# Six plain row pairs instead of eight in a masked graph-attention layer, with operands made in the first phase

## The edit

Only the first 4 row pairs share a load of all 8 banks ("tall"), row pairs 4 and 5 are plain with the load layout of the fast ones, and row pairs 6 to 31 are fast. In the first phase VectorE takes the logits straight from x (max(x, mean) times a2, summed), GpSimd corrects them for the mean and scales them and makes the scale and shift of g, ScalarE makes g at once from x, two of three masks (Tanh instead of Sigmoid), and for the 12 column pairs of 6 of the 16 quads the operands t_all are made there too. The 20 other column pairs follow from the end of the tall stage on, one per load, two per load in the fast stage. The 7 products of a fast row pair rotate over the 8 banks, the last two loads of the kernel are taken product by product, and the last row pair is finished in four pieces and stored in two. Loads of x are issued from SyncE. The core of the diff:

```diff
-CLASSIC_CHUNKS = 2
+TALL_PAIRS = 4
+PLAIN_PAIRS = 6
 GROUPS = 8
 GROUP_PAIRS = 4
+EARLY_QUADS = (2, 4, 6, 8, 10, 12)
...
 PRODUCTS = ((M_3, PLANE_A11, T_3), (M_6, PLANE_A21, T_6), (M_7, PLANE_A22, T_7), (M_5, PLANE_S1, None),
-            (M_4, PLANE_S2, T_4), (M_1, PLANE_S3, T_1), (M_2, PLANE_S4, None))
+            (M_1, PLANE_S3, T_1), (M_2, PLANE_S4, None), (M_4, PLANE_S2, T_4))
 WITH_DEN = (M_3, M_5, M_6, M_7)
...
     def by_act(n):
-        return n >= CLASSIC and (n - CLASSIC) % GROUPS in ACT_GROUPS
+        if n < TALL:
+            return n % 3 != 1
+        if n < FIRST_FAST:
+            return n % 2 == 1
+        return (n - FIRST_FAST) % GROUPS in ACT_GROUPS
...
+    def halves_of(n):
+
+        return ((0, 2, 4, 3, 5)[n % 5],) if n < FIRST_FAST else (2 * (n % SLOTS), 2 * (n % SLOTS) + 1)
...
+            def store_row(pair, a, count):
+                sp.wait_ge(out_ready, count)
+                sp.dma_start(out_tiles[:, 2 * pair + a, :], rows[:, pair % 4, a, :]).then_inc(out_stored[pair % 4], 16)
...
+            def logits(quad):
+                half = quad % 2
+                own = slice(quad * QUAD, quad * QUAD + QUAD)
+                pool.wait_ge(a2_sum_ready, 1)
+                pool.tensor_scalar(mean_part[:, half, :], neg_mean[:, half, :], a2_sum[:, 0:1], None, ALU.mult)\
+                    .then_inc(mean_part_ready, 1)
+                pool.wait_ge(mean_part_ready, quad + 1)
+                pool.wait_ge(v_part_ready, quad * QUAD + QUAD)
+                pool.tensor_tensor(v_sum[:, half, :], v_part[:, half, :], mean_part[:, half, :], ALU.add).then_inc(v_sum_ready, 1)
+                pool.wait_ge(v_sum_ready, quad + 1)
+                if quad >= 2:
+                    pool.wait_ge(e_ready, quad - 1)
+                pool.tensor_tensor(v[:, half, :], v_sum[:, half, :], rstd[:, own], ALU.mult).then_inc(v_ready, 1)
+
+            def scales(quad):
+                half = quad % 2
+                own = slice(quad * QUAD, quad * QUAD + QUAD)
+                pool.wait_ge(e_ready, quad + 1)
+                pool.tensor_tensor(g_scale[:, own], rstd[:, own], e_all[:, own], ALU.mult).then_inc(scales_ready, 1)
+                pool.tensor_tensor(g_shift[:, own], shift[:, own], e_all[:, own], ALU.mult).then_inc(scales_ready, 1)
+                if quad >= 2:
+                    pool.wait_ge(g_ready, g_count(quad - 2))
+                pool.tensor_copy(g_quad[:, half, :, F], e_all[:, own]).then_inc(scales_ready, 1)
...
+            def logit_parts(quad):
+
+                half = quad % 2
+                dve.wait_ge(mean_var_done, quad * QUAD + QUAD)
+                if quad >= 2:
+                    dve.wait_ge(v_sum_ready, quad - 1)
+                for t in range(QUAD):
+                    if quad >= 1:
+                        dve.wait_ge(v_part_ready, quad * QUAD - QUAD + t + 1)
+                    dve.scalar_tensor_tensor(out=v_dump[:, t, :], in0=x_tile(quad * QUAD + t), scalar=mean_var[:, half, t, 0:1],
+                                             in1=a2, op0=ALU.max, op1=ALU.mult, accum_out=v_part[:, half, t:t + 1])\
+                       .then_inc(v_part_ready, 1)
...
+            def sum_quad(quad):
+                index = EARLY_QUADS.index(quad)
+                tiles = g_quad[:, quad % 2, :, 0:F].rearrange("p (b t) (h c) -> p b t h c", b=2, h=2)
+                dve.wait_ge(g_made, quad * QUAD + QUAD)
+                if index == 0:
+                    dve.wait_ge(a2_in_psum, 1)
+                else:
+                    dve.wait_ge(t_ready, index)
+                dve.tensor_tensor(t_quad[:, :, T_4:T_6, :], tiles[:, :, 0, :, :], tiles[:, :, 1, :, :], ALU.subtract)
+                dve.tensor_tensor(t_quad[:, :, T_6:T_1, :], tiles[:, :, :, 0, :], tiles[:, :, :, 1, :], ALU.add)
+                dve.tensor_tensor(t_quad[:, :, T_1, :], tiles[:, :, 0, 0, :], tiles[:, :, 1, 1, :], ALU.add)\
+                   .then_inc(t_sums_done, 1)
+
+            def low_quad(quad):
+                dve.wait_ge(t_hi_ready, EARLY_QUADS.index(quad) + 1)
+                pairs = slice(2 * quad, 2 * quad + 2)
+                dve.tensor_tensor(t_low(pairs), t_quad[:, :, :, :], t_high(pairs), ALU.subtract).then_inc(t_ready, 1)
...
+                if piece == 3:
+                    dve.wait_ge(evacuated, COUNT * index + 7)
+                    dve.tensor_tensor(m(M_4), m(M_1), m(M_4), ALU.subtract).then_inc(finished, 1)
+                    done(18)
+                    add_rows(0, M_4, 1, 0, finished)
+                    done(19)
+                    add_rows(0, M_4, 1, 1, out_ready)
...
-                if quad + 1 < QUADS:
+            logit_parts(1)
+            for quad in range(QUADS):
+                if quad >= 1 and quad + 1 < QUADS:
                     statistics(quad + 1)
-                logits(quad)
-                make_mask(2 * quad)
-                make_mask(2 * quad + 1)
...
+                    logit_parts(quad + 1)
                 low_parts(quad)
-
-            dve.wait_ge(e_ready, QUADS)
-            dve.wait_ge(rstd_ready, QUADS)
-            dve.wait_ge(shift_ready, QUADS)
-            dve.tensor_tensor(g_scale[:, :], rstd[:, :], e_all[:, :], ALU.mult).then_inc(scales_ready, 1)
-            dve.tensor_tensor(g_shift[:, :], shift[:, :], e_all[:, :], ALU.mult).then_inc(scales_ready, 1)
...
+            following = 0
+            for n in range(TALL, LOADS):
+                group = (n - TALL) % GROUPS
+                pair = TALL_PAIRS + (n - TALL) // GROUPS
+                step = n - TALL
                 if not by_act(n):
                     make_mask(n)
-                sum_planes(n)
-                group = (n - CLASSIC) % GROUPS
-                pair = CLASSIC_PAIRS + (n - CLASSIC) // GROUPS
-                if group == 1 and pair == CLASSIC_PAIRS:
-                    finish_classic(1)
-                if pair > CLASSIC_PAIRS and group in (1, 2, 3):
+                if n >= FIRST_FAST:
+                    sum_planes(n)
+                if step == 0:
+                    finish_plain(0)
+                    exponent_differences()
+                    dve.wait_ge(r_squared_ready, 1)
+                    dve.tensor_scalar(too_long[:, :], r_squared[:, :], R_MAX * R_MAX, None, ALU.is_gt).then_inc(too_long_ready, 1)
+                if step in (2, 4, 6):
+                    finish_plain(step // 2)
+                for _ in range(2 if n >= FIRST_FAST else 1):
+                    if following < len(late):
+                        sum_pair(following)
+                        if following >= 1:
+                            low_pair(following - 1)
+                        following += 1
+                        if following == len(late):
+                            low_pair(following - 1)
+                            exponent_columns(1)
+                        elif late[following] == COLUMNS[1]:
+                            exponent_columns(0)
+                if group == 0 and TALL_PAIRS < pair <= PLAIN_PAIRS:
+                    finish_plain(pair - 1)
+                if pair > PLAIN_PAIRS and group in (1, 2, 3):
                     finish_pair(pair - 1, group - 1)
-            for piece in range(3):
+            finish_pair(PAIRS - 1, 0)
...
+            def weight_sums():
+                act.wait_ge(a2_ready, 1)
+                nc.scalar.activation(h_rows[:, 1, 0, :], a2, ACT.Square, accum_out=norm2[:, 0:1])\
+                    .then_inc(norm2_ready, 1)
+                nc.scalar.activation(h_rows[:, 1, 1, :], a2, ACT.Copy, accum_out=a2_sum[:, 0:1])\
+                    .then_inc(a2_sum_ready, 1)
...
+            def make_quad(quad):
                 half = quad % 2
-                act.wait_ge(shift_ready, quad + 1)
+                own = slice(quad * QUAD, quad * QUAD + QUAD)
+                act.wait_ge(scales_ready, 3 * quad + 3)
+                if quad >= 2:
+                    act.wait_ge(g_ready, g_count(quad - 2))
+                if quad - 2 in EARLY_QUADS:
+                    act.wait_ge(t_sums_done, EARLY_QUADS.index(quad - 2) + 1)
                 for t in range(QUAD):
                     at = quad * QUAD + t
-                    nc.scalar.activation(h1[:, half, t, 0:F], x_tile(at), ACT.Relu, bias=shift[:, at:at + 1],
-                                         scale=rstd[:, at:at + 1]).then_inc(h_ready, 1)
-                act.wait_ge(exp_bias_ready, 1)
-                act.wait_ge(v_ready, quad * QUAD + QUAD)
-                nc.scalar.activation(e_all[:, quad * QUAD:quad * QUAD + QUAD], v[:, half, :], ACT.Exp, bias=exp_bias[:, 0:1])\
-                    .then_inc(e_ready, 1)
-                act.wait_ge(ones_ready, 1)
-                act.wait_ge(e_ready, quad + 1)
-                act.wait_ge(h_ready, quad * QUAD + QUAD)
-                for t in range(QUAD):
-                    at = quad * QUAD + t
-                    nc.scalar.activation(g[:, 0, at, 0:C], h1[:, half, t, 0:C], ACT.Copy, scale=e_all[:, at:at + 1])\
```

(145 more changed lines are left out.)

478 lines of the change are left out of this document (269 added, 209 removed).

## The program it belongs to

```python
h = jnp.maximum(_layernorm(x, axis=-1), 0.0)        # x: 8192 x 256, f32
s1 = h @ W1.T + b1                                  # 128 hidden columns
s2 = h @ W2.T
u = s1 @ w + bw[0]
v = s2 @ w
raw_att = u[:, None] + v[None, :]
att = jax.nn.softmax(jnp.where(adj > 0, raw_att, NEG_BIG), axis=1)   # adj: 8192 x 8192, int32
prop = att @ h
adj_mask = (jnp.sum(adj, axis=1) > 0)[:, None]
prop = adj_mask * prop + (1.0 - adj_mask) * h
out = x + (0.5 * prop + 0.5 * h)
```

## Baseline

| what | value |
|---|---|
| median of 3 runs | 862.01 us |
| the profiled execution: its own time | 860.09 us |
| the profiled execution: its span in the trace | 858.6 us |
| PE / PEld busy | 831.6 us (97%) / 722.2 us (84%) |
| VectorE (DVE) busy | 654.5 us (76%) |
| ScalarE (ACT) busy | 410.3 us (48%) |
| GpSimd (POOL) busy | 49.1 us (6%) |
| mean DMA rate, adjacency and x in, rows out | 343 GB/s, 294.90 MB |
| share of the chain of waits: PE / DMA / DVE / ACT | 58% / 23% / 12% / 5% |

### Profiler output for the unedited kernel

One profiled execution on the slowest core, in us unless ns is written; L12 is line 12 of the kernel. 1 busy time (PEld: TensorE's weight loads), 2 busy tenths in 40 slices (PEclk: granted clock), 3 DMA queues, 4 the chain that ended last, 5 costly groups with the idle time before them and its releaser, 6 DMA issues.

```text
span 858.6 us, 18204 instructions
## 1 busy us (share of the span) xinstructions
PE 831.6 (97%) x7448; PEld 722.2 (84%) x7448; DVE 654.5 (76%) x1709; ACT 410.3 (48%) x571; POOL 49.1 (6%) x75
## 2 busy tenths in 40 slices
PE   6999999999989999999999999999999999999995
PEld 5778888888878888888888888788888888888885
DVE  7999989798894777767676877677786777767775
ACT  4555573454543444534454454355444444545443
POOL 4333420000000000000000000000000000000000
PEclk9999999999999999999999999999999999999998
DMA  8999986998849999999999999999999999999992
GB/s 351 406 360 362 359 324 250 395 360 298 303 170 387 376 346 366 368 360 375 352 368 361 358 349 357 351 353 357 364 334 356 360 382 361 373 356 359 344 346 83
DMA packets 50802, 294.90 MB, mean 343 GB/s; under 512 B 5536, under 2 KB 5664, under 8 KB 17952
## 3 DMA queue, kind: packets, MB, share of 16 engines
q1 hardware_dynamic: 46368, 285.36, 88.1%
q10 hardware_dynamic: 4352, 8.39, 2.9%
HBM read 285.34 MB, written 8.39 MB: 342 GB/s over the span
## 4 chain that ended last, share of the span: by engine, by line
PE 58%; DMA 23%; DVE 12%; ACT 5%; issue 1%; SPq 1%; POOL 0%; DVEq 0%; POOLq 0%; ACTq 0%
PE ps L691 40%; DMA adj_sb<-in_adj_tiled 21%; PE ps L659 19%; ACT mask L588 4%; DVE mask L289 3%; DMA out<-rows 1%; DVE g L323 1%; DVE stats L278 1%; DVE h_rows L313 1%; DVE mask L299 1%; DVE rows L438 1%; DVE rows L433 1%; DVE mask L302 1%; DMA w_a<-in_w 0%; DVE stage L428 0%
## 5 line engine op out<-in xcount | busy, mean ns | idle before, releaser
L691 PE MATMUL ps<-t_all,mask 128*128 128x258 f16 (+1 forms) x3840 | 489.0, 273 | 6.3 <-issue 3.1
L691 PEld LDWEIGHTS ps<-t_all,mask 128*128 128x128 fp8e4 x3840 | 370.5, 97 | 63.8 <-issue 3.9
L588 ACT ACTIVATE mask<-adj_sb,mask_bias 128x2048 uint8<-128x2048 int32 x96 | 192.1, 2002 | 274.3 <-DMA adj_sb<-in_adj_tiled 265.7
L659 PE MATMUL ps<-g,mask 128*128 128x257 f16 x2048 | 226.6, 273 | 6.3 <-DVE g L323 4.5
L691 PE MATMUL ps<-g,mask 128*128 128x258 f16 (+1 forms) x1536 | 232.1, 273 | 0.0
L289 DVE TENSOR_SCALAR mask<-adj_sb 128x2048 uint8<-128x2048 int32 x160 | 195.0, 1223 | 45.7 <-DMA adj_sb<-in_adj_tiled 32.8
L659 PEld LDWEIGHTS ps<-g,mask 128*128 128x128 fp8e4 x2048 | 197.8, 97 | 35.3 <-DVE mask L289 7.8
L299 DVE TENSOR_TENSOR mask<-mask 128x512 uint16<-128x512 uint16 x192 | 81.5, 424 | 130.2 <-ACT mask L588 126.9
L691 PEld LDWEIGHTS ps<-g,mask 128*128 128x128 fp8e4 x1536 | 148.5, 97 | 21.5
L605 ACT ACTIVATE stage<-ps 128x258 f32<-128x258 f32 (+1 forms) x168 | 64.0, 385 | 39.3 <-PE ps L691 32.9
L305 DVE TENSOR_TENSOR mask<-mask 128x256 uint16<-128x256 uint16 x192 | 56.1, 292 | 6.5
(11 more groups left out here) (74 smaller groups left out, 288.2 us busy)
## 6 DMA issues: line engine op xcount, KB each, us to landing
adj_sb<-in_adj_tiled SPq DMA_DIRECT2D x256, 1024.0 KB, 7.3
t_all<-in_x ACTq DMA_DIRECT2D x16, 512.0 KB, 9.1
rows<-in_x SPq DMA_DIRECT2D x32, 256.0 KB, 8.3
out<-rows SPq DMA_DIRECT2D x32, 256.0 KB, 4.0
w_a<-in_w SPq DMA_DIRECT2D x1, 128.0 KB, 4.3
w_col<-in_ww SPq DMA_DIRECT2D x1, 0.5 KB, 2.5
```

The source lines that it names most:

```text
L588: nc.scalar.activation(mask[:, slot, 0:LOAD], adj_sb[:, slot, :], ACT.Sigmoid, bias=mask_bias[:, 0:1], scale=100.0)\
L659: done = nc.tensor.matmul(ps[:, k, 0:C], tiles_f8[:, n % SLOTS, t, k, :], g[:, s, 2 * pair + t, 0:C], start=pair == 0 and t == 0 and s == ...
L691: done = nc.tensor.matmul(sums, planes_f8[:, n % SLOTS, plane, c, :], moving, start=pair == 0, stop=pair == PAIRS - 1)
```

## On the chip

Change in run time: +1.7%.

The changed kernel is slower: 876.22 us (median of 4 runs, 875.17 to 881.41) beside 863.13 us for the kernel before (4 runs). The ratio over all these runs is 1.0173, with a 95% interval of 1.0135 to 1.0211; the two medians alone are 1.5% apart. In the profiled executions the spans are 873.5 and 858.6 us, so 14.9 us are to be found.

A forecast was written before the change was run, and what follows sets the result against it. TensorE was taken to bound the kernel nearly everywhere. The sum was 862.0 - 6.2 (row pairs) - 1.5 (transition) + 2 (first phase) - 0 (end) = 856.3 us, or 855 us with fast-stage stalls spread better; range 845 to 867 us.

The forecast's parts named there:

- the transition: Between plain and fast stages: some 3 us of TensorE waiting again, yet a gain of 1 to 2 us with the clock.
- the end: Last loads: needing the last mask sooner costs about 2 us of waiting, smaller last store and earlier pieces return it; net zero.
- fewer stalls: Fast stage: some stalls spread better, taking the forecast from 856.3 to 855 us.
- The saving: TensorE: two row pairs moved from plain (27.8 us) to fast (24.7 us) save 2 x 3.1 = 6.2 us.
- I add 2 us of idle time: First phase: ScalarE needs about 7.7 us per early quad, 6.4 us per other, TensorE 6.96 us; 2 us lost.
- The rival, too much early operand work: First phase: ScalarE and VectorE have too much work per early quad; with that work cut, 856 to 861 us.
- a theory of latency alone: First phase: the chain through GpSimd holds it; with early work cut, over half the plain-stage excess stays, over 865 us.
- The way to the other side: First phase: each quad's VectorE, GpSimd, ScalarE chain takes over 8 us instead of 6.96, 16 times: 872 us.

## Afterwards

### Why the prediction was wrong

**What it said.** 855 us (845 to 867), from 6.2 us saved by two row pairs moved from plain to fast, 1.5 us gained at the transition, 2 us lost in the first phase, nothing at the end and some 1.3 us from fewer stalls in the fast stage. The measured median is 876.22 us against 863.13 us before, slower by 1.73% over all runs of both.

**The saving held.** A plain row pair is 256 matmuls at 108.7 ns, a fast one 224 at 110.4 ns. The fast stage took 601.3 us for 24 row pairs and 651.0 us for 26, so 24.9 us for one more, beside 27.8 us for a plain one. Six microseconds were saved there, as forecast. The fewer stalls came as well: the old fast stage had 3.1 us of waiting for masks and free banks, the new one has none but the 4.1 us at its start.

**The step that failed: "I add 2 us of idle time" for the first phase.** It measured 20.7 us, or 23.8 us when the old kernel's 3.1 us at the transition are counted apart. The plain stage took 32.3 us more than its matmuls need, where the old one took 11.6 us more. In it TensorE waited 20.4 us with no matmul running (6.2 us for other engines and 3.1 us before the fast stage in the old kernel), and most of the rest goes with the granted clock, 0.90 to 0.92 in five of the six 20 us stretches from 20 to 140 us (1.00 in all of them in the old kernel). By these traces some 11 us of the 20.7 are waiting and some 10 us are matmuls that took longer. The prediction compared work with work: it gave ScalarE 7.7 us in an early quad and 6.4 us in another beside TensorE's 6.96 us, and the sizes of that work were right (a Relu 0.587 us, the copies 1.06 and 1.25 us, a mask 1.90 us). But ScalarE was busy only 87 us of the 124 us from 14 to 138 us, and VectorE 93 us. They did not lack capacity; they stood still, waiting for each other. That VectorE, ScalarE and GpSimd would wait in a ring was left out of the sum.

**The main cause** is the order of the queues with one quad of lookahead. GpSimd's scale and correction of the logits, 3.7 us from the first operation (neg_mean) to the last (v), stand between VectorE's statistics and ScalarE's exponential. The masks that ScalarE now makes stand behind that exponential, TensorE and the adjacency slots wait for these masks, and VectorE's next statistics stand behind what ScalarE and the slots release. So TensorE is held to the length of a whole turn (from one quad's statistics to the next quad's), 9.3 us in the mean, where its own matmuls of a quad need 7.0. With VectorE's statistics and logit parts alone moved one quad further ahead, and all work kept, the kernel took 859.6 us instead of 876.2 us: ScalarE's wait for v fell from 30.5 to 6.7 us, the mean turn to 7.6 us and the plain stage from 199.3 to 181.4 us. With the exponential moved behind the masks instead, it took 863.5 us.

The chain from statistics to exponential is not new, and it was longer in the old kernel. There one quad's statistics, GpSimd's part and exponential read:

```profile
83.38 1.40 DVE L278 BATCH_NORM_STATS2 stats<-t_all 128x6 f32<-128x256 f32 x4
...
85.27 0.29 POOL L252 TENSOR_TENSOR neg_mean<-mean_var,minus_one 128x4 f32<-128x4 f32 x1 [3.34 <-DVE mean_var L281]
...
87.86 1.08 POOL L260 TENSOR_TENSOR shift<-neg_mean,rstd 128x4 f32<-128x4 f32 x1
...
93.66 0.30 ACT L542 ACTIVATE e_all<-v,exp_bias 128x4 f32<-128x4 f32 x1 [2.60 <-DVE h_rows L313]
```

That is 10.3 us, with 3.7 us on GpSimd, against 5.7 us in the changed kernel (72.33 to 78.05 us). What is new is what stands behind it, ScalarE's masks; moving the exponential behind them took 12.7 us off.

**The rival, too much early operand work, is part of the same ring.** With the sums, high and low parts of the 12 early column pairs cut out, the kernel, which then leaves out that part of the computation, took 860.8 us (a single run), which a theory of latency alone had not forecast. With both edits it took 855.0 us, so the two gains of 16.6 and 15.4 us overlap by 10.8 us. The operand work costs 15.4 us as long as the turn is the limit and 4.6 us when it is not. Not every link carries the loss by itself: with the high parts put ahead of the exponential the kernel still took 875.7 us; in its trace the ring closes through the adjacency slots instead. Whether the lower clock would have come without the waits was not tried by itself; nor was what the loads of x cost that now stand in SyncE's queue ahead of adjacency loads (0.38 us each, 14 of them).

**The way to the other side was named and given too small a chance.** The prediction called a quad chain of over 8 us the strongest way to a slower kernel, with 872 us, and gave it a chance of 0.13 for over 1% slower; the measured turns are 6.2 to 11.9 us, 9.3 in the mean, and the measured 876.2 us lie 4 us above its 872. The old trace held a sign of it, ScalarE's exponentials waiting for the logits from 14 to 125 us:

```profile
ACT e_all L542 <- DVE h_rows L313: 42.1, 15, 5.0
```

That did little harm, 6.2 us of waiting on TensorE, as no mask stood behind them: VectorE made all. The change put masks there. The prediction counted their 1.33 x 2.00 us and not what they would wait for.

**The transition and the end.** At the transition a wait of some 3 us was forecast, and a gain of 1.5 us with the clock; TensorE waited 4.1 us for VectorE's masks instead of 3.1 us, with a granted clock of 0.91 in the stretch (0.92 in the old one), so the gain did not come. At the end nothing was forecast, and it is 0.9 us shorter (7.9 us instead of 8.8 us after the last product); the 2 us of waiting that product by product was to cost did not occur, as the last products ran without a gap. The kernel starts its main work 0.9 us later (15.3 us instead of 14.4 us).

**Tanh instead of Sigmoid** cost no change of tables though it alternates with Exp in every quad: the changed trace has one table load, 1.28 us, and the old one has two. The Trainium skill, "ScalarE: Activation LUTs", section "Table sets: the hidden batching unit", puts exp and tanh in one set and sigmoid in another; the traces agree.

### What to carry to other kernels

Before work is moved into a phase, follow one unit of it (here a quad) through every engine's queue and back, and compare the length of that turn with the period of the bound engine; here the other engines' busy shares were all at about 75% or less while the turn was the limit. A long chain alone does no harm: look at what stands behind its end in each queue. Work that the bound engine needs soon should not stand in a queue behind an operation that waits for another engine's long chain. If it must, let the start of the chain run a further unit ahead: here that took one more quad of statistics and no buffer.

### What the runs showed of the hardware

Small GpSimd operations took 0.20 us, or up to 1.5 us when one of VectorE's longer operations on two tensors, or one of its masks, was running. In the changed kernel:

```profile
59.32 1.23 DVE L423 TENSOR_TENSOR g<-stage,g 128x1028 f16<-128x1028 f32 x1 [4.11 <-ACT g L728]
...
59.55 1.06 POOL L373 TENSOR_TENSOR g_scale<-rstd,e_all 128x4 f32<-128x4 f32 x1 [3.08 <-ACT e_all L709]
60.56 0.19 POOL L374 TENSOR_TENSOR g_shift<-shift,e_all 128x4 f32<-128x4 f32 x1
60.67 1.49 DVE L467 TENSOR_TENSOR t_all<-rows,t_all 128x1280 f16<-128x1280 f32 x1
60.70 1.51 POOL L377 COPY stage<-e_all 128x4 f32<-128x4 f32 x1
```

g_scale ends at 60.61 us, just after VectorE's operation (60.55 us), and the copy at 62.21 us, just after the next (62.16 us); g_shift, which starts in the gap between them, takes 0.19 us. So these VectorE operations stretch a chain of small GpSimd ones. Others do not: each neg_mean starts just after a logit operation of VectorE (74.22 and 74.17 us in one turn), and the 14 of them from 14 to 138 us took 0.20 us in the mean. The Trainium skill, "SBUF — State Buffer", section "SBUF: two separate sides", states that the two engines share a port pair as an "exclusive lock, not a bandwidth split", among others when VectorE's operation has two inputs in SBUF (here L423 and L467) and the GpSimd one reads SBUF; the rows of g_scale and of the copy agree with it.
